# Sparse attention on Trainium2: four threshold counts instead of five, shorter VectorE sequences, and the flag read beside a long operation

### What does this kernel compute?

```python
def reference(x, txt, ...):            # 4 batch entries of 1536 tokens x 64
    h = concat(tok(x), txt)
    h = h + L0_attn(ln(h)); h = h + L0_ffn(ln(h))
    h = h + L1_attn(ln(h))              # two heads of 32: the stacks of q and k
    h = h + L1_ffn(ln(h))
    h = h + L2_attn(ln(h))              # the sparse attention
    h = h + L2_ffn(ln(h)); h = h + L3_attn(ln(h)); h = h + L3_ffn(ln(h))
    return h

def L2_attn(x, W, b):                   # TOP_K = 64
    value = einsum('bnd,ed->bne', x, W) + b
    normed_x = x / maximum(norm(x, axis=-1, keepdims=True), 1e-12)
    cos_sim = einsum('bnd,bmd->bnm', normed_x, normed_x)
    vals, inds = top_k(cos_sim, 64)
    sparse = zeros_like(cos_sim).at[b_idx, n_idx, inds].set(vals)
    return einsum('bnm,bmd->bnd', softmax(sparse, axis=-1), value)
```

### Which lines change?

The number of counts goes from five to four, and with it the number of held rows from six to five and of slots by one. The measure of a count becomes the smaller of the distance and a flatter line (`BEND`, `BENT_BY`), the bracket starts wider, with fixed end values, and no longer shrinks the ends by `KEEP`. In `move` the operations are reordered and some read the counts directly. In `select` the two products and their sums become two operations with an accumulator, the work row alternates between two buffers, the long operation that keeps the chosen values now stands between the flag's computation and its load, and the fallback begins with a drain. In `stack_vec` the low parts of k are written by one operation over 128 partitions instead of two over 32, with a factor per partition from `minus_low`, a tile that was there before for another phase.

```diff
--- before.py
+++ after.py
@@ -38,11 +38,11 @@
 E3, HC3 = 8, 85
 TOPK = 64
 
-PASSES = 5
+PASSES = 4
 ROWS_HELD = PASSES + 1
-START_Z, BRACKET_Z = 1.712, 0.4
-START_COUNT = 40.0
-KEEP = 0.7
+START_Z, BRACKET_Z = 1.712, 1.0
+START_END = 217.8
+BEND, BENT_BY = 0.6, 20.0
 BIG = float(2.0 ** 100)
 NEG = -4e30
 LN_EPS, RMS_EPS = 1e-5, 1e-6
@@ -77,9 +77,9 @@
         "var_ready": 1, "normed": 2},
     "sim2": {"pool_step": 1, "rstd_ready": 1, "squared": 2, "root_ready": 1, "xt_copied": 6, "xt_psum": 6, "v_psum": 2,
         "square_psum": 1, "vec_step": 12, "centred": 2, "var_ready": 1, "normed": 3, "length_ready": 1},
-    "attn2": {"deviation": 1, "row_copied": 12, "counted": 60, "probs_ready": 12, "pt_by_act": 12, "moments_psum": 2,
-        "scores_ready": 12, "unsure_summed": 12, "pt_psum": 12, "strips_ready": 12, "ctx_ready": 12, "vec_step": 222,
-        "var_ready": 1, "thresholds_ready": 16, "unsure_ready": 12, "sparse_ready": 12, "pt_by_vec": 7,
+    "attn2": {"deviation": 1, "row_copied": 12, "counted": 48, "probs_ready": 12, "pt_by_act": 12, "moments_psum": 2,
+        "scores_ready": 12, "unsure_summed": 12, "pt_psum": 12, "strips_ready": 12, "ctx_ready": 12, "vec_step": 164,
+        "var_ready": 1, "thresholds_ready": 15, "unsure_ready": 12, "sparse_ready": 12, "pt_by_vec": 8,
         "strips_copied": 12, "ctx_copied": 12},
     "moe2": {"squared": 2, "root_ready": 1, "xt_copied": 6, "hid_ready": 12, "halves_copied": 3, "xt_psum": 6,
         "logit_psum": 1, "hid_psum": 12, "halves_psum": 3, "out_psum": 2, "vec_step": 13, "centred": 2, "var_ready": 1,
@@ -303,10 +303,10 @@
         work = qup[:, 0, :]
         twice = big[:, 0:2 * P].rearrange("p (w r d) -> p w r d", w=2, r=2)
         spread = big[:, 0:4 * P].rearrange("p (w h r d) -> p w h r d", w=2, h=2, r=4)
-        sparse = work
+        sparse = (qup[:, 0, :], qup[:, 1, :])
         both_halves = qup[:, 1, :]
         qt = qlo[:, 0, :]
-        row_copy = (held[:, 0, :], held[:, 1, :], big[:, S:2 * S], big[:, 3 * S:4 * S], qlo[:, 1, :], qup[:, 1, :])
+        row_copy = (held[:, 0, :], held[:, 1, :], big[:, S:2 * S], big[:, 3 * S:4 * S], qlo[:, 1, :])
         qv = big[:, 0:2 * 512].rearrange("p (s n) -> p s n", s=2)
         rt1 = big[:, 1024:2048].rearrange("p (s n) -> p s n", s=2)
         rt2 = big[:, 2048:3072].rearrange("p (s n) -> p s n", s=2)
@@ -343,14 +343,15 @@
 
         spare = ctxt[:, :, :].rearrange("p t d -> p (t d)")
         moments = spare[:, 0:D + 1]
-        cur = spare[:, 80:80 + 2 * T].rearrange("p (k n) -> p k n", k=2)
+        wide = spare[:, 432:432 + 10 * T].rearrange("p (n c) -> p n c", c=10)
+        cur = wide[:, :, 0:2].rearrange("p n k -> p k n")
         ends = spare[:, 112:112 + 4 * T].rearrange("p (w k n) -> p w k n", w=2, k=2)
         signs = spare[:, 160:160 + T]
         masks = spare[:, 176:176 + 3 * T].rearrange("p (k n) -> p k n", k=3)
         steps = spare[:, 224:224 + 3 * T].rearrange("p (k n) -> p k n", k=3)
-        below = spare[:, 272:281]
         place = spare[:, 288:289]
-        chosen = spare[:, 296:304]
+        places = spare[:, 296:304]
+        over = spare[:, 408:408 + 2 * T].rearrange("p (k n) -> p k n", k=2)
         near = spare[:, 304:320].rearrange("p (k e) -> p k e", k=2)
         pick = spare[:, 320:322]
         unsure = spare[:, 328:329]
@@ -554,10 +555,14 @@
         def stack_vec(ph, dve):
             for i, (hd, j, w) in enumerate(stack_blocks()):
                 dve.wait_ge(*ph.after("high_ready", i + 1))
-                for a, b in (((64, 128),), ((32, 64), (96, 128)))[w]:
-                    part = (q_stack, k_stack)[w][a:b, hd, 512 * j:512 * (j + 1)]
-                    ins = nc.vector.scalar_tensor_tensor(part.bitcast(F32R), ps[a:b, 3 + i % 5, :],
-                                                         (float(32 ** -0.5), 1.0)[w], part, ALU.mult, ALU.subtract)
+                if w == 0:
+                    part = q_stack[D:P, hd, 512 * j:512 * (j + 1)]
+                    ins = nc.vector.scalar_tensor_tensor(part.bitcast(F32R), ps[D:P, 3 + i % 5, :],
+                                                         float(32 ** -0.5), part, ALU.mult, ALU.subtract)
+                else:
+                    part = k_stack[:, hd, 512 * j:512 * (j + 1)]
+                    ins = nc.vector.scalar_tensor_tensor(part.bitcast(F32R), part, minus_low[:, 0:1], ps[:, 3 + i % 5, :],
+                                                         ALU.mult, ALU.add)
                 ins.then_inc(*ph.mark("low_ready"))
             for i in range(2):
                 dve.wait_ge(*ph.after("v_psum", i + 1))
@@ -828,7 +833,7 @@
 
         def counts_in(s):
 
-            return [(s - k + 1, k) for k in (4, 3, 2, 1, 5) if 0 <= s - k + 1 < T]
+            return [(s - k + 1, k) for k in (*range(PASSES - 1, 0, -1), PASSES) if 0 <= s - k + 1 < T]
 
         def counted_by(s):
             return sum(len(counts_in(i)) for i in range(s + 1))
@@ -918,7 +923,7 @@
                 n = counted_by(s) - len(counts_in(s)) + i
                 if n >= 3:
                     act.wait_ge(*ph.after("counted", n - 2))
-                nc.scalar.activation(counted_out[n % 3], row_copy[unit % ROWS_HELD], ACT.Sign, scale=-1.0, bias=cur[:, 0, unit:unit + 1],
+                nc.scalar.activation(counted_out[n % 3], row_copy[unit % ROWS_HELD], ACT.Sign, scale=-1.0, bias=wide[:, unit, 1:2],
                                      accum_out=signs[:, unit:unit + 1]).then_inc(*ph.mark("counted"))
 
             def weigh(u):
@@ -926,7 +931,7 @@
                 act.wait_ge(*ph.after("sparse_ready", u + 1))
                 if u >= 1:
                     act.wait_ge(*ph.after("pt_psum", u))
-                nc.scalar.activation(prob[:, 0, :], sparse, ACT.Exp, accum_out=rowsum[:, u:u + 1]).then_inc(*ph.mark("probs_ready"))
+                nc.scalar.activation(prob[:, 0, :], sparse[u % 2], ACT.Exp, accum_out=rowsum[:, u:u + 1]).then_inc(*ph.mark("probs_ready"))
 
             def turned(u):
 
@@ -966,12 +971,13 @@
                 link(nc.vector.tensor_tensor(st[:, 1, :], st[:, 0, :], st[:, 0, :], ALU.mult))
                 link(nc.vector.tensor_tensor(st[:, 2, :], st[:, 2, :], st[:, 1, :], ALU.subtract))
                 nc.vector.tensor_scalar(st[:, 3, :], st[:, 2, :], 1e-12, None, ALU.max).then_inc(*ph.mark("var_ready"))
-                nc.vector.memset(ends[:, 0, 1, :], 2.0 * START_COUNT)
-                nc.vector.memset(ends[:, 1, 1, :], -2.0 * START_COUNT)
+                nc.vector.memset(ends[:, 0, 0, :], START_END)
+                nc.vector.memset(ends[:, 1, 0, :], -START_END)
+                nc.vector.tensor_scalar(places, K("iota8"), -2.0, float(S - 2 * TOPK + 16), ALU.mult, ALU.add)
                 dve.wait_ge(*ph.after("deviation", 1))
-                for to, z in ((ends[:, 0, 0, :], START_Z - BRACKET_Z), (ends[:, 1, 0, :], START_Z + BRACKET_Z)):
+                for to, z in ((ends[:, 0, 1, :], START_Z - BRACKET_Z), (ends[:, 1, 1, :], START_Z + BRACKET_Z)):
                     nc.vector.scalar_tensor_tensor(to, st[:, 4, :], z, st[:, 0, :], ALU.mult, ALU.add)
-                nc.vector.scalar_tensor_tensor(cur[:, 0, :], st[:, 4, :], START_Z, st[:, 0, :], ALU.mult, ALU.add)\
+                nc.vector.scalar_tensor_tensor(cur[:, 1, :], st[:, 4, :], START_Z, st[:, 0, :], ALU.mult, ALU.add)\
                     .then_inc(*ph.mark("thresholds_ready"))
                 dve.wait_ge(*ph.own("thresholds_ready"))
 
@@ -982,23 +988,24 @@
                 at = slice(a, b)
                 pair = [P, 2, n]
                 dve.wait_ge(*ph.after("counted", counted_by(s) - (1 if s >= PASSES - 1 else 0)))
-                link(nc.vector.tensor_scalar(cur[:, 1, at], signs[:, at], -1.0, float(S - 121), ALU.mult, ALU.add))
-                nc.vector.tensor_tensor(masks[:, 0, at], cur[:, 1, at], cur[:, 1, at], ALU.mult)
-                nc.vector.tensor_scalar(masks[:, 1, at], cur[:, 1, at], 0.0, None, ALU.is_ge)
-                nc.vector.tensor_scalar(masks[:, 2, at], cur[:, 1, at], 0.0, None, ALU.is_lt)
-                link(nc.vector.tensor_scalar(ends[:, :, 1, at], ends[:, :, 1, at], KEEP, None, ALU.mult))
+                nc.vector.tensor_scalar(over[:, 0, at], signs[:, at], -1.0, float(S - 121), ALU.mult, ALU.add)
+                nc.vector.tensor_scalar(over[:, 1, at], signs[:, at], -BEND, BEND * (S - 121) + BENT_BY, ALU.mult, ALU.add)
+                nc.vector.tensor_scalar(masks[:, 1, at], signs[:, at], float(S - 121), None, ALU.is_le)
+                link(nc.vector.tensor_scalar(masks[:, 2, at], signs[:, at], float(S - 121), None, ALU.is_gt))
+                link(nc.vector.tensor_tensor(cur[:, 0, at], over[:, 0, at], over[:, 1, at], ALU.min))
                 for w in range(2):
                     ins = nc.vector.copy_predicated(ends[:, w, :, at], masks[:, 1 + w, at].unsqueeze(1).to_broadcast(pair).bitcast(I32),
                                                     cur[:, :, at])
                 link(ins)
```

(43 more changed lines are left out.)

### Where does the old version spend its time?

One profiled execution on the slowest core, in us unless ns is written; L12 is line 12 of the kernel. 1 busy time (PEld: TensorE's weight loads), 2 busy tenths in 40 slices (PEclk: granted clock), 3 DMA queues, 4 the chain that ended last, 5 costly groups with the idle time before them and its releaser, 6 DMA issues. The chain is left out here.

```text
span 4824.8 us, 73144 instructions
## 1 busy us (share of the span) xinstructions
PE 3934.2 (82%) x28088; PEld 2824.8 (59%) x28088; DVE 2837.7 (59%) x6154; ACT 2435.9 (50%) x4174; POOL 191.4 (4%) x464
## 2 busy tenths in 40 slices
PE   7887866989887964899897875798888886798888
PEld 6674644667564743577565644376656554476656
DVE  5556656666545658466645738566645747566645
ACT  4454676455332665455342657355442559355442
POOL 0000000000100000000100000000100000000100
PEclk9998977999888976999988987899888887899988
DMA  3000000000000000000000000000000000000000
GB/s 99 7 0 0 2 18 1 1 1 1 1 1 4 1 18 1 1 1 1 1 1 4 1 18 1 0 1 1 1 1 4 1 1 1 1 1 1 1 1 4
DMA packets 28793, 25.24 MB, mean 5 GB/s; under 512 B 10630, under 2 KB 27014, under 8 KB 28042
## 3 DMA queue, kind: packets, MB, share of 16 engines
q1 hardware_dynamic: 28442, 20.60, 1.6%
HBM read 19.02 MB, written 1.57 MB: 4 GB/s over the span
## 5 line engine op out<-in xcount | busy, mean ns | idle before, releaser
L750 ACT ACTIVATE big<-ps,negmax 128x1024 f32<-128x1024 f32 (+1 forms) x672 | 599.7, 899 | 217.5 <-DVE negmax L783 217.5
L736 ACT COPY big<-ps 128x512 f32<-128x512 f32 x672 | 393.7, 586 | 439.0 <-PE ps L677 435.7
L783 DVE TENSOR_REDUCE negmax<-ps 128x1 f32<-128x1536 f32 x336 | 589.9, 1758 | 38.0 <-PE ps L649 20.0
L677 PE MATMUL ps<-cst,big 128*128 128x128 f32 x4032 | 507.1, 276 | 27.7 <-ACT big L750 27.2
L677 PEld LDWEIGHTS ps<-cst,big 128*128 128x128 f32 x4032 | 448.6, 142 | 44.5 <-ACT big L750 36.2
L454 PE MATMUL ps<-cst 128*128 128x512 f32 x592 | 312.2, 685 | 89.8 <-issue 40.3
L1271 DVE TENSOR_REDUCE row_max<-ps 128x1 f32<-128x512 f32 (+3 forms) x384 | 220.7, 590 | 183.7 <-PE ps L1125 91.4
L693 PE MATMUL ps<-big,v 128*32 128x128 f32 (+1 forms) x8064 | 321.9, 277 | 8.1 <-DVE ctxt L1291 6.0
L693 PEld LDWEIGHTS ps<-big,v 128*32 128x32 f32 (+1 forms) x8064 | 233.6, 113 | 63.2 <-ACT big L736 53.8
L454 PEld LDWEIGHTS ps<-cst 128*128 128x128 f32 x592 | 126.9, 222 | 239.7 <-issue 200.3
L1639 ACT ACTIVATE big<-ps 85x512 f32<-85x512 f32 x192 | 113.5, 593 | 302.3 <-PE ps L1916 302.2
(11 more groups left out here) (437 smaller groups left out, 7748.9 us busy)
## 6 DMA issues: line engine op xcount, KB each, us to landing
rw<-in_w_route SPq DMA_DIRECT2D x128, 64.5 KB, 1.8
cst<-in_consts SPq DMA_DIRECT2D x1, 1994.0 KB, 16.3
cst<-in_consts SPq DMA_DIRECT2D x2, 768.0 KB, 22.9
out_dram<-res SPq DMA_DIRECT2D x4, 384.0 KB, 2.8
experts_in<-in_consts SPq DMA_DIRECT2D x1, 1360.0 KB, 28.1
qup<-in_patches SPq DMA_DIRECT2D x4, 260.0 KB
hall<-in_pe_low SPq DMA_DIRECT2D x2, 384.0 KB, 10.1
hall<-in_pe_up SPq DMA_DIRECT2D x2, 384.0 KB, 11.4
```

Source lines behind the costliest of these rows:

```text
L677: ins = nc.tensor.transpose(turned_bank(kind, u, g)[:, i * P:(i + 1) * P], prob[:, slot_of(kind, u), (4 * g + i) * P:(4 * g + i + 1) * P], ...
L736: copy(pt[:, slot_of(kind, u), g, 0:n], turned_bank(kind, u, g)[:, 0:n]).then_inc(*ph.mark(copier(kind, g)))
L750: nc.scalar.activation(prob[:, slot_of(kind, u), cols], src[:, cols], ACT.Exp, bias=bias, accum_out=part_sum[:, u, k:k + 1]).then_inc(*ph. ...
L783: nc.vector.tensor_reduce(negmax[:, u:u + 1], flat[:, 0:n], AX.X, ALU.max, negate=True)\
```

### How long did it take before?

| | value |
|---|---|
| time, median of 3 (us) | 4829.01 (4823.28 to 4839.16) |
| the profiled execution's own time (us) | 4826.62 |
| its span (us) | 4824.8 |
| mean granted PE clock | 0.886 |
| PE busy (us, share) | 3934.2 (82%) |
| DVE busy | 2837.7 (59%) |
| ACT busy | 2435.9 (50%) |
| POOL busy | 191.4 (4%) |

### Faster or slower?

Run time went down by 2.9%.

The kernel after takes 4685.85 us (median of four, 4681.37 to 4686.81) against 4826.15 us; the ratio is 0.9708 (0.9693 to 0.9723). The profiled executions differ by 141.0 us (spans 4824.8 and 4683.8 us).

A forecast was written before the change was run, and what follows sets the result against it. ACT was taken to set the pace of full sparse-attention slots, with DVE close behind. 99 us from the slots plus 6 us from the stacks, less 8 us for handshakes, gave 97 us off: 4732 us, between 4668 and 4815 us.

The forecast's parts named there:

- ACT sets the pace of a full slot, DVE is close behind, both must shrink: Sparse attention: ACT busy 11.58 of 11.66 us in a full slot; DVE close behind, leading in the last slots.
- One ramp slot (a slot before the first selection) of 8.7 us and 1.35 us in each of twelve slots, 25 us per entry: Sparse attention: one four-count slot removed, 8.7 us, and 16 us from twelve selecting slots; 25 us per entry, 99 in all.
- DVE loses the stall behind the flag's load, 0.9 to 1.2 us, and 0.5 us of small operations: DVE's selection: 0.9 to 1.2 us stall hidden by the 1.8 us selection, 0.5 us fewer small operations; move keeps its length.
- 8 us off for handshakes that shorter slots expose: Sparse attention: 8 us counted against the gain for handshakes between the engines in the shorter slots.
- The number of units in the exact rounds stays near two, give or take two: Fallback in sparse attention: new measure keeps units near two, give or take two, about 31 us each; most of the range.
- The low parts of k, 1.5 us per entry: Stacks: low parts of k from 1.40 to about 0.70 us per block; 1.5 us per entry, 6 us.
- The way to slower that was named: Exact rounds: with one count fewer, five more units fall back, costing 155 us, about 4887 us; slower 0.09.

### Why was the prediction right in direction and in how the slots shrink, and too cautious by 43 us?

The main cause of the gain is that ACT and DVE were shortened together in the sparse attention, with one slot of its pipeline gone. That phase gave 136.5 of the 141.0 us of span: 104.9 us from the slots, 31.6 us from one unit of rows that no longer needs the exact rounds. The forecast was 97 us less, 4732 us; measured were 140 us less, 4685.85 us, inside the range of 4668 to 4815.

- **ACT sets the pace of a full slot, DVE is close behind, both must shrink: right, and shown from both sides.** With the four counts alone, DVE's sequences left as they were, full slots without a fallback came to 10.8 to 11.9 us instead of 11.7, with ACT waiting for DVE, and the pipeline gave about 40 us. With five counts and the rest of the change but for the second work buffer, full slots stayed at 11.68 us and only the late ones fell, from 10.4 to 9.2 us: 20 us in the phase. The whole change gave 104.9 us, so some 45 us are in neither half. At most 10 of them can belong to the second work buffer, by an estimate from the trace; the rest exists only because both engines were shortened. In the kernel after, two neighbouring full slots took 10.29 and 10.14 us, with ACT busy for 10.15 and 10.06 us of them; two full slots in each of the last three entries took 10.8 to 11.1 us because ACT waited for DVE, so the two engines are nearly level now.
- **One ramp slot (a slot before the first selection) of 8.7 us and 1.35 us in each of twelve slots, 25 us per entry: right, a little low.** Measured were 25.8 to 26.7 us in the three entries whose fallbacks did not change. The first Exp came 11.4 us earlier (10.8 in the third entry), where the ramp slot and the first of the twelve were counted at 10.05; the eleven steps behind it shrank by 1.42, 1.29, 1.26 and 1.20 us each in the four entries (in the third, without the fallback that went), a little under 1.35 on average. So the excess lies at the start of an entry, and not in the steps.
- **DVE loses the stall behind the flag's load, 0.9 to 1.2 us, and 0.5 us of small operations: right.** DVE's idle time ahead of the last copy of a selection went to nothing. With the long selection put back ahead of the flag it stood 46.6 us over 48 selections, 0.97 each, but the kernel lost only about 26 us, because ACT's 10.1 us cover the rest. The four small operations behind the MAX8 of a selection took 0.74 us before (median) and the two in their place take 0.41, and the step from the last operation of the move to the first long one of the selection fell from 0.33 to 0.21 us: 0.45 us together. The move itself kept about its length, as forecast (2.05 and 1.96 us).
- **8 us off for handshakes that shorter slots expose: this step failed.** The slots and the stacks were counted at 99 and 6 us and gave 104.9 and 6.5, so nothing had to be taken off their sum; only about 2 us came back in other phases. ACT does wait for DVE in a few full slots, but that is already inside the 104.9. Of the 43 us, this term is 8, the unit that no longer falls back 31.6, and the slots 6, less those 2.
- **The number of units in the exact rounds stays near two, give or take two: inside its bounds, but its middle failed and cost the most.** One of two went, which was worth 31.6 us, the largest part of the 43. That unit was also safe with five counts and the new measure, while the unit of the second entry falls back in either, so it is the new measure and not the number of counts that saved it. That the number stayed low at all was held without a row or a run that showed it, and the direction of the result hung on it: in this the prediction was lucky.
- **What holds the fallbacks down.** The prediction took the new measure as one thing. Four counts with the old one sent 14 units through the exact rounds and made the kernel 6.9% slower. With the bend taken out of the new one nothing changed: still one unit, 4676.55 us. With the old narrow bracket 11 units fell back, with the ends shrunk by 0.7 again 31. So the wide bracket and the unshrunk ends are needed together, and the bend, taken out with these two in place, is idle on these data. Why the two work only as a pair was not tested.
- **The low parts of k, 1.5 us per entry: right.** One operation over 128 partitions took 0.75 us, two over 32 took 1.40 together, and the stage ended 1.6 us earlier per entry, as TensorE and ACT then bound it: DVE now waits 0.16 us for ACT ahead of each of these operations, and ACT 0.26 us for TensorE ahead of nearly every block. The Trainium skill, page "VectorE: DVE Perf Modes", section "Why `tensor_reduce` can't reduce along partition axis", describes the 128 partition lanes as independent pipelines that stream along the free dimension, by which four times the partitions cost no more time. The trace agrees within 0.06 us: 0.75 against 0.69 for one operation of 32 partitions, which had no per-partition factor.

The way to slower that was named, more units in the exact rounds at about 31 us each, is real: with four counts and the old bracket the kernel took 4983 us, with the ends shrunk again 5649, which is 30 to 32 us of span for each unit more. It did not happen here because the bracket and the ends were changed with the count.

### What carries over to other kernels?

Where two engines alternate and are within a few tenths of a microsecond of each other, measure each half of a change alone before crediting either: here about 40 and 20 us alone were 105 us together, of which at most 10 us can belong to a part that neither half had. A loop whose length depends on data is priced as number times cost: read the cost from one taken branch in the trace, and hold the number as the widest term of the range, since two constants moved it from 1 to 11 of 48 without changing an instruction, and one small operation more moved it to 31. A register load that decides a branch can be hidden by issuing a long independent operation just ahead of it; what it is worth is what of the stall the other engine did not already cover.

### What did the runs show of the hardware?

The load of the flag into a register runs beside a VectorE operation issued ahead of it: with the 1.82 us operation in flight, DVE's next operation started with no idle time in the 47 selections without a fallback, against 0.86 to 1.22 us of standing with that operation put ahead of the flag. A `scalar_tensor_tensor` of eight elements per partition with an accumulator took 0.22 us and 0.08 us more to read the accumulator, and a second one started 0.14 us behind the first. From the timeline of the kernel after, the pair and the operation behind it:

```profile
703.55 0.22 DVE L1040 SCALAR_TENSOR_TENSOR ctxt<-ctxt 128x8 f32<-128x8 f32 x1
703.69 0.08 DVE L1040 DVE_READ_ACCUMULATOR ctxt<-ctxt 128x1 f32 x1
703.69 0.22 DVE L1040 SCALAR_TENSOR_TENSOR ctxt<-ctxt 128x8 f32<-128x8 f32 x1
703.84 0.08 DVE L1040 DVE_READ_ACCUMULATOR ctxt<-ctxt 128x1 f32 x1
703.96 0.16 DVE L1043 TENSOR_TENSOR ctxt<-ctxt 128x1 f32<-128x1 f32 x1
```

The operation behind it started 0.41 us after the pair's start; with the four small operations of the kernel before it was 0.74 us.
